# Clearing and combining on GpSimd in small pieces, and the root steps of the first attention spread over four slots

### Which function is being tuned?

```python
# layer 0 attention: 16 heads of 64
q = _l2norm(q) * q_scale
k = _l2norm(k) * k_scale
...
# layer 1 attention: 16 heads of 8
scores = jnp.einsum('bhtd,bhsd->bhts', q, k)
mask = jnp.where(causal, 0.0, -jnp.inf)
probs = jax.nn.softmax((scores + mask) / jnp.sqrt(jnp.float32(dh)), axis=-1)
out = jnp.einsum('bhts,bhsd->bhtd', probs, v)
...
# layer 1 experts: two of eight per token
out = ye[idx1, pos1] * (w1 * keep1)[:, None] + ye[idx2, pos2] * (w2 * keep2)[:, None]
...
x = x + _L1_attn_ref(xn, ...) + _L1_ffn_ref(xn, ...)
```

### Which lines change?

The clearing of `prob_diag` is cut into 12 memsets that cover only the columns left of the diagonal, and the wait for it moves from ScalarE (ahead of its first exponential) to TensorE (ahead of the first product with a diagonal buffer). The weighting of the gathered rows goes from one instruction to 32, the addition from two to 32. The three Newton steps that shared slot 24 go to slots 24, 25 and 26, after the guess in slot 23.

```diff
-NEXT0.newton = {ENDS0[2]: (0,), ENDS0[2] + 1: (1, 2, 3)}
+NEXT0.newton = {ENDS0[2] + k: (k,) for k in range(NEWTON + 1)}
...
-            pool.memset(prob_diag[:, :, :, :], 0.0).then_inc(left_zero, 1)
+            for r in range(1, TPQ):
+                for a in range(HPG1):
+                    pool.memset(prob_diag[:, r - 1, a, 0:P * r], 0.0).then_inc(left_zero, 1)
...
-            weights = mem.weights[1][:, :].unsqueeze(2).to_broadcast([P, CHOICES, D])
-            pool.tensor_tensor(back[:, :, :], back[:, :, :], weights, ALU.mult).then_inc(combined, 1)
-            for k in range(2):
-                pool.wait_ge(combined, k + 1)
-                pool.tensor_tensor(mem.acc[:, :, :], mem.acc[:, :, :], back[:, NT * k:NT * k + NT, :],
-                                   ALU.add).then_inc(combined, 1)
+            for c in range(CHOICES):
+                weights = mem.weights[1][:, c:c + 1].to_broadcast([P, D])
+                pool.tensor_tensor(back[:, c, :], back[:, c, :], weights, ALU.mult).then_inc(combined, 1)
+            for c in range(CHOICES):
+                pool.wait_ge(combined, CHOICES + (c - NT + 1 if c >= NT else 0))
+                pool.tensor_tensor(mem.acc[:, c % NT, :], mem.acc[:, c % NT, :], back[:, c, :], ALU.add).then_inc(combined, 1)
...
+                if m == 1:
+                    pe.wait_ge(left_zero, (TPQ - 1) * HPG1)
...
-            act.wait_ge(left_zero, 1)
...
-                        dve.wait_ge(combined, 3)
+                        dve.wait_ge(combined, 2 * CHOICES)
```

### What did one profiled run look like?

One profiled execution on the slowest core, in us unless ns is written; L12 is line 12 of the kernel. 1 busy time (PEld: TensorE's weight loads), 2 busy tenths in 40 slices (PEclk: granted clock), 3 DMA queues, 4 the chain that ended last, 5 costly groups with the idle time before them and its releaser, 6 DMA issues. The chain is left out here.

```text
span 1987.8 us, 36054 instructions
## 1 busy us (share of the span) xinstructions
PE 1592.0 (80%) x13931; PEld 804.5 (40%) x13931; DVE 1155.7 (58%) x2098; ACT 885.3 (45%) x1438; POOL 832.8 (42%) x476
## 2 busy tenths in 40 slices
PE   1468549879999898899988998345997888898888
PEld 1235424435455454544535443223654323323332
DVE  6313347785565655556575560481166889768971
ACT  0112214535656464565645455022321666546666
POOL 1500463564676757668676879260001111400000
PEclk9779858989999999999999999567998999869999
DMA  4113210000000000000000000123321001000000
GB/s 160 51 35 94 59 25 14 11 6 23 12 13 18 13 23 7 25 7 18 18 13 16 10 18 6 67 79 98 96 68 34 11 14 31 9 12 8 2 10 14
DMA packets 57110, 62.01 MB, mean 31 GB/s; under 512 B 12890, under 2 KB 42862, under 8 KB 56046
## 3 DMA queue, kind: packets, MB, share of 16 engines
q1 hardware_dynamic: 52846, 51.32, 8.2%
q0 software_dynamic: 4096, 8.40, 1.6%
HBM read 40.34 MB, written 18.48 MB: 30 GB/s over the span
## 5 line engine op out<-in xcount | busy, mean ns | idle before, releaser
L1584 POOL TENSOR_TENSOR a_prob_sum<-a_prob_sum,a_prob 128x1024 f32<-128x1024 f32 (+2 forms) x224 | 486.0, 2170 | 164.5 <-ACT a_prob L1532 143.6
L1532 ACT ACTIVATE a_prob<-a_st,a_table 128x512 f32<-128x512 f32 (+3 forms) x640 | 351.8, 626 | 309.7 <-PE a_st L1410 155.3
L1652 DVE TENSOR_REDUCE a_maxima<-a_ring 128x16 f32<-128x512 f32 (+3 forms) x640 | 353.5, 600 | 172.6 <-PE a_ring L1342 128.4
L1935 DVE TENSOR_REDUCE a_maxima<-a_mx 128x1 f32<-128x512 f32 (+3 forms) x640 | 353.1, 604 | 80.9 <-PE a_mx L1927 39.5
L1437 PE MATMUL a_ot<-a_prob,a_values 128*64 128x512 f32 (+3 forms) x1280 | 279.1, 553 | 0.0
L2191 ACT ACTIVATE a_prob<-a_st 128x1024 f32<-128x1024 f32 x224 | 216.6, 1022 | 96.6 <-PE a_st L2106 77.2
L1919 PE MATMUL a_mx<-a_ks,a_qs 32*128 32x512 f16 (+3 forms) x640 | 174.9, 369 | 44.7 <-DVE a_maxima L1935 39.2
L1342 PE MATMUL a_ring<-a_k_hi,a_q_hi 64*128 64x512 f16 (+3 forms) x640 | 156.1, 369 | 61.7 <-DVE a_maxima L1652 38.8
L1410 PE MATMUL a_st<-a_q_hi,a_k_hi 64*128 64x512 f16 (+4 forms) x704 | 129.9, 336 | 0.0
L2122 PE MATMUL a_ot<-a_prob,values_all 128*32 128x512 f32 x896 | 128.9, 649 | 0.2 <-ACT a_sums L2182 0.2
L1410 PE MATMUL a_st<-a_q_lo,a_k_hi 64*128 64x512 f16 (+4 forms) x704 | 128.8, 334 | 0.0
(11 more groups left out here) (265 smaller groups left out, 2683.0 us busy)
## 6 DMA issues: line engine op xcount, KB each, us to landing
a_rden<-rden_wide SPq DMA_DIRECT2D x64, 128.0 KB, 2.9
f_w<-in_w SPq DMA_DIRECT2D x28, 256.0 KB, 2.9
expert_in<-zeros SPq DMA_DIRECT2D x5, 1024.0 KB, 11.1
f_rows<-expert_in SPq DMA_DIRECT2D x16, 256.0 KB, 3.4
expert_out<-f_result SPq DMA_DIRECT2D x16, 256.0 KB, 2.2
shared_w<-in_w SPq DMA_DIRECT2D x12, 256.0 KB, 2.9
a_table<-in_head_table SPq DMA_DIRECT2D x16, 140.5 KB, 2.2
parts<-part_t SPq DMA_DIRECT2D x4, 512.0 KB
```

Of the source, the lines that this page charges most:

```text
L1532: e = act.activation(prob[:, s % NPROB, a, c0:QW], ps_st[s % 2][:, a, c0:QW], ACT.Exp, bias=table[x][:, a, at:at + 1])
L1584: pool.tensor_tensor(into[:, :, c0:QW], into[:, :, c0:QW], here[:, :, c0:QW], ALU.add).then_inc(added, 2 if r == TPQ - 2 else 1)
L1652: dve.reduce_max(maxima[:, qt // TPQ, a, qt % TPQ, at:at + count], bank[:, 0:hi - lo].rearrange("p (w k) -> p w k", k=WINDOW), AX_X).then_ ...
L1935: dve.reduce_max(own.maxima[:, qt // TPQ, a, qt % TPQ, n:n + 1], bank[:, 0:hi - lo], AX_X).then_inc(done, 1)
```

### How long did it take before?

| what | value |
|---|---|
| median of 3 runs | 1981.93 us (1979.71 to 1986.19) |
| time of the profiled execution | 1989.61 us |
| its span | 1987.8 us, mean granted clock 0.908 |
| TensorE matmuls busy | 1592.0 us (80%) |
| VectorE busy | 1155.7 us (58%) |
| ScalarE busy | 885.3 us (45%) |
| GpSimd busy | 832.8 us (42%) |
| GpSimd's waits for the last root step, first attention | 22.4 us, 5 times |
| first attention, second attention (from the start) | about 320 to 1230 us, about 1530 to 1987 us |

### What was expected?

It took TensorE as the busiest engine, each wait costing its length and the clock left behind. Terms 16 + 4.5 + 13 = 33 us off 1981.9, with 1.5 us given back: 1950 us, range 1938 to 1969.

### What happened to the run time?

Run time went down by 1.2%.

The changed kernel takes 1959.45 us (median of 4 runs, 1951.51 to 1968.15) beside 1981.49 us of the kernel before (4 runs, 1979.71 to 1986.19) on the same chip: ratio 0.9882, 95% interval 0.9846 to 0.9919. That is 22 us less, inside the range of the prediction but 9 us above its likeliest value. The two profiled executions are further apart than the medians: spans of 1987.8 and 1955.7 us, 32 us. This gap between 22 and 32 is what the experiments are about.

A forecast was written before the change was run, and what follows sets the result against it.

The forecast's parts named there:

- The combination, forecast at 14 to 17 us: Second attention: GpSimd's multiplication in pieces frees a_neg_max and TensorE; about 17 us lost there, 3 of them the wait itself.
- The clock would hold with pieces: Combination in second attention: with pieces of 128 elements, a_neg_max waits for one piece at most; mean clock was 0.78.
- The clearing, forecast at 4.5 us: Memset of 5.22 us holds a_neg_max for 4.99 us; twelve pieces, half the elements, leave a few tenths: gain 4.5 us.
- The root steps, forecast at 10 to 17 us: First attention, five pairs: one root step per slot fits VectorE's idle time; 2 to 3.5 us gained for each pair.
- GpSimd's later start would be covered: First attention: GpSimd's addition starts about a slot later, and four probability buffers should cover that.
- The strongest way to the other side: Back-to-back GpSimd pieces hold a_neg_max some 10 us; later addition stalls ScalarE in five pairs: about 1992 us; slower had 0.03.

### Why was the prediction right in its direction, and why a third of its gain did not come?

The main cause of the shorter time is that three places, in which small instructions of VectorE stood on TensorE's path, no longer hold it up: the kernel went from 1981.49 to 1959.45 us, ratio 0.9882 (0.9846 to 0.9919). Each part made it faster when it was done alone: the root steps with ratio 0.9941 (0.9917 to 0.9965), the clearing with 0.9958 (0.9932 to 0.9984), the combination with 0.9960 (0.9927 to 0.9992); their product is 0.986. That would be 28 us, more than the 22 measured, but each of the three intervals reaches 5 to 6.5 us to either side; the sum by the traces, at the end of this part, is closer.

- **The combination, forecast at 14 to 17 us, gives 4 to 7 us as a rule.** This step was mis-sized. The mechanism was right: a VectorE instruction of 16 elements ended with GpSimd's multiplication of 7.03 us beside it, 3.24 us after its start, and with pieces of 0.36 us it took 0.17 us. That it is the meeting and not the size was shown by starting the unchanged large instructions after this VectorE instruction: from the last gather to the end it took 251.4 us, the same as in both traces of the whole change, against 269.1 before. The error was to take the cost from one profiled execution, whose clock stood at 0.50 for 44 us behind the wait. Two other traces with the same multiplication and the same wait of 3 us had spells of low clock of 3.4 and 10 us behind it, and up to the next of these VectorE instructions they lost 4.4 and 6.8 us, where the kernel before lost 17.8 in its profiled run. With six more such multiplications the kernel took 1.0185 (1.0126 to 1.0244) times as long, 6 us for each, and again one spell of six was long, 44 us. So the price of one such wait is 3 us and a clock penalty that varied from 1 to 15 us, and one trace is one draw of it. It fits that the profiled run of before took 1989.61 us and the median run 1981.93, 8 us less. How often the long spell comes is known only from two in nine, and one of ten runs with the combination in pieces alone took 1995.32 us, 20 us over their median, so times that long also come without this wait.
- **The clock would hold with pieces.** It did in both traces of the whole change. It did not in the one with the combination in pieces alone: a spell of 10 us came at the same slot, though the VectorE instruction took 0.49 us and TensorE had no long wait. What began that spell stays open.
- **The clearing, forecast at 4.5 us, gives 6.1 us.** From the first memset to the last gather it took 180.5 us with this part alone, and 186.6 before. The held VectorE instruction gives 4.7 us (4.99 to 0.27). The forecast left out what the wait that moved from ScalarE to TensorE gives: ScalarE's table load of 1.28 us now runs during the clearing, and no longer ahead of the first exponential. The two make up the 6.1 us: the first exponential comes 5.85 us after the start of the first memset in place of 11.91.
- **The root steps, forecast at 10 to 17 us, give about 9 us.** Four pairs took 464.8 us with this part alone and 472.1 before, 1.8 us for each pair and not the 2 to 3.5 that were counted; over the whole first attention the gain is 8.5 us in the mean of three traces. The local gain was as forecast, 3.2 us: TensorE's wait at the row sums fell from 2.40 to 0.84 us, and the matmuls behind it from 1.88 to 1.08 us. The step that failed is that GpSimd's later start would be covered. The four probability buffers did cover it, ScalarE waited for them 1.1 us in all, in the kernel before as in the changed one; but GpSimd also scales the output of the block before, after its additions, and TensorE's projection now waits 1.62 us for that in a pair where it did not wait before. Over the whole first attention these waits grew from 8.5 to 24.4 us with this part alone.
- **The strongest way to the other side did not come.** It was that pieces of GpSimd back to back never let VectorE in between. They do: beside 32 of them in a row the VectorE instruction took 0.17 us, and 0.49 us in another run, about one piece at most. The Trainium skill, page "Trainium Architecture — The Big Picture", section "What this means for kernel authors", says that VectorE and GpSimd share a pair of ports under an exclusive lock, not a split of the bandwidth. The traces agree: the instruction of 16 elements ended 0.03 us after the multiplication did, while four of VectorE's reductions out of PSUM took 2.59 us beside it and 2.48 us just ahead of it.

By the traces the parts add up to 8.5 + 6.1 + 4 to 7 = 19 to 22 us. Measured were 22.0 us, and 20 us by the ratio of 0.9899 when the whole change was run a second time. The two first traces were 32 us apart because GpSimd's multiplication meeting the small VectorE instruction cost 17.8 us in one of them, 11 to 13 us more than in the two other traces that have it alone. The forecast's three terms, 16, 4.5 and 13 us, add up to 33.5 and not 33, which changes nothing here.

### What carries over to other kernels?

Look for tiny VectorE instructions from memory to memory that TensorE waits for, and see what GpSimd does beside them: cut its large instruction into pieces of a few tenths of a microsecond, or start it just after the small one. Both gave 251.4 us here for the stretch behind the gathers (the pieces once 255.3 us), and the second leaves GpSimd's own time as it was. What a wait of TensorE costs through the clock is not to be read from one execution: compare the profiled run's time with the median, and look at a second trace when they differ. Here the profiled run was 8 us over the median of 1981.93, and a dip was priced from it that two further traces did not have. When work moves on an engine that does two kinds of work in program order, follow the second kind too: here the additions could start later without holding anyone up, and the output scaling behind them could not.

### What did the runs show of the hardware?

The granted clock knows two levels in these traces, 1.00 and 0.50. Ten times in them GpSimd's large multiplication held back the small VectorE instruction; nine times TensorE waited 2.95 to 3.41 us behind it, and a spell of the low level began within that wait or shortly behind it. The tenth time TensorE waited 1.00 us, the spell of the time before ended meanwhile, and the clock stood at 1.00 behind it. The spells lasted 44 us twice, 17 and 14 us once each, 10 us three times and 3.4 us twice, so waits of nearly the same length were followed by spells more than ten times apart. In the longest of the run with six more multiplications TensorE was busy for 42.16 of 45 us, so a busy engine did not by itself bring the clock back. The Trainium skill, page "TensorE: Matmul & The Clock Gate", section "Part 1: The HAM clock gate (the "warmup" mystery)", describes the low clock as the default state from which activity releases the engine, with a clock gate that takes one of two settings. The two levels agree with the traces; the 42.16 of 45 us at the low level agree less well with a release by activity, and there the measurement decides. A spell can also begin with no wait above 0.30 us in the 4 us ahead of it, as in the run with the combination in pieces alone; what begins such a spell, and what sets its length, stays open.

Cutting costs GpSimd less than one might fear: 32 multiplications of 128 elements took 11.50 us against 7.03 us for one of 4096, so 0.14 us more for each piece, and 32 additions of 128 elements 13.29 us against 9.10 us for two of 2048.
